# Non-local attention on one core: first context load in three pieces, x in two, column sums moved

## The chip, the cores and the metric

One core of a Trainium2 chip. The metric is the device time of one execution in microseconds, the median of three runs.

## What is computed

Sixteen batches; x and ctx are 16 x 512 x 1024 in fp32, the inner width is 256. The names below are shortened, the inputs' prefix is left out.

```python
g_x     = conv1x1(g_w, g_b, ctx).transpose(0, 2, 1)
theta_x = conv1x1(theta_w, theta_b, x).transpose(0, 2, 1)
phi_x   = conv1x1(phi_w, phi_b, ctx)
W  = einsum('bnc,bcm->bnm', theta_x, phi_x) / phi_x.shape[-1]
y  = einsum('bnm,bmc->bnc', W, g_x).transpose(0, 2, 1)
wy = conv1x1(w_w, w_b, y)
wy = bn_gamma * (wy - bn_mean) * rsqrt(bn_var + 1e-5) + bn_beta
return wy + x
```

## The kernel before

There is no softmax, so the kernel reorders the products: per batch it makes the Gram matrix of ctx (512 x 512), T = Gram times phi, Q = T times Z (Z is g times the scaled w, made once), theta of x, and the output as Q times theta. Every fp32 operand is split into a high and a low fp32r part, and each product is three matmuls (high by high, high by low, low by high).
VectorE transposes the ctx chunks (eight of 128 positions for a batch), ScalarE rounds the high part, GpSimd subtracts for the low part, and TensorE takes a chunk once both exist. The chunks, the high parts of x and the sums over ctx of the next batch are made while TensorE works on the present one.
Batch 0 has nothing ahead of it: its ctx comes in two halves of 1 MB, each as four transfers of 256 KB on the queues of SyncE and ScalarE, and the weights and x follow in the same queues. TensorE runs 14 warm-up matmuls until then. In batch 0 alone the sums over ctx go through a matmul with ones (column_sums), between the first and the second block of T.

Of the kernel before, what the change touches and what calls it, by code (L numbers as in the profile page):

```python
# [23 lines left out]
P = 128  # L24
# [3 lines left out]
def xattn_kernel(nc, x, ctx_in, theta_w, theta_b, phi_w, phi_b, g_w, g_b, w_w, w_b,  # L28
                 bn_gamma, bn_beta, bn_mean, bn_var, out):
    B, C, N = x.shape  # L30
    CI = theta_w.shape[0]
    KC = C // P
# [42 lines left out]
    DVE_MOVES = [(a, d) for a in range(4) for d in range(4) if (a, d) not in ACT_MOVES]  # L75
    T_BANK = [0, 1, 2, 0]
    Q_BANK = [1, 2]
# [8 lines left out]
    with ExitStack() as ctx:  # L86
# [3 lines left out]
        def sem(name):  # L90
            return ctx.enter_context(nc.semaphore(name))
# [84 lines left out]


        VECTORS = (w_b, bn_beta, bn_mean, theta_b, phi_b, g_b)

        def load_first_ctx(eng, parts, half):  # L180
            src = ctx_in[0].rearrange("(k q) (a n) -> a q k n", q=32, a=QT)
            cols = slice(half * (QN // 2), (half + 1) * (QN // 2))
            for a in parts:
                eng.dma_start(ctx_sb[32 * a:32 * a + 32, :, cols], src[a][:, :, cols]).then_inc(in_first[half], 16)

# [20 lines left out]
        TP_BANK = [wbank[1], wbank[2], wbank[0], wbank[3]]  # L206
        S_BANK = wbank[3]
        Z_BANK = [wbank[1], wbank[2], wbank[4], wbank[0]]
        ZB_BANK = wbank[3]
# [9 lines left out]
        in_w4 = sem("in_w4")  # L219
        in_ctx = [sem(f"in_ctx{h}") for h in range(2)]  # L220
        in_x = [sem(f"in_x{p}") for p in range(2)]
        stored = sem("stored")
# [5 lines left out]
        zb_done, zb_taken = sem("zb_done"), sem("zb_taken")  # L228
        in_first = [sem(f"in_first{h}") for h in range(2)]
        first_lo = sem("first_lo")  # L230
# [59 lines left out]
        def first(b):  # L290
            return isinstance(b, int) and b == 0

        def batches(eng, body):

            body(0, 0, 0, True, True)
            body(1, 0, 1, True, True)
            with eng.Fori(1, B // 2 - 1) as t:
                body(2 * t, t, 0, True, True)
                body(2 * t + 1, t, 1, True, True)
            body(B - 2, B // 2 - 1, 0, True, False)  # L300
            body(B - 1, B // 2 - 1, 1, False, False)
# [5 lines left out]
        def _(sp):  # L307
# [7 lines left out]
            def load_x(b, par):  # L315
                sp.dma_start(x_sb[par][:, :, :], x[b].rearrange("(m p) n -> p m n", p=P)).then_inc(in_x[par], 16)

            sp.dma_start(norm_rows[KC:2 * KC, :], bn_var.rearrange("(m p) -> m p", p=P)).then_inc(in_norm, 16)
            load_first_ctx(sp, (0, 1), 0)
            load_first_ctx(sp, (0, 1), 1)  # L320
            load_vectors(sp, range(0, 3))
            sp.dma_start(w_nat, w_w.rearrange("(m p) c -> p m c", p=P)).then_inc(in_w1, 16)
            load_x(0, 0)
            sp.dma_start(theta_nat, theta_w.rearrange("(k p) c -> p k c", p=P)).then_inc(in_w4, 16)
            sp.dma_start(phi_nat[:, :, :], phi_w.rearrange("(k p) c -> p k c", p=P)).then_inc(in_w3, 16)
            sp.dma_start(g_nat, g_w.rearrange("(k p) c -> p k c", p=P)).then_inc(in_w2, 16)
            sp.dma_start(bp_row[:, :], phi_b.partition_broadcast(P)).then_inc(in_bp, 16)
            sp.wait_ge(ctxT_made, RING)
# [41 lines left out]
        def _(pool):  # L370
# [41 lines left out]
            def prep_ctx(b):  # L412
                for c in range(CH):
                    if c == RING:
                        add_halves(b)
                    if c == RING + 2:
                        add_folded(b)
                    pool.wait_ge(ctxT_hi_made, CH * b + (c + 1))
                    lo_part(b, c, ctxT_lo_made)

            def prep_x(b, par):
                for k in range(KC):
                    pool.wait_ge(x_hi_made, KC * b + (k + 1))
                    nc.gpsimd.tensor_tensor(x_lo[:, k, :], x_sb[par][:, k, :], f(x_hi[:, k, :]),  # L424
                                            ALU.subtract).then_inc(x_lo_made, 1)
# [21 lines left out]
        def _(act):  # L447
            def hi(dst, src, sem_):
                nc.scalar.activation(dst, src, ACT.Copy).then_inc(sem_, 1)  # L449
# [5 lines left out]
            def prep_x(b, half, par):  # L455
                act.wait_ge(in_x[par], 16 * half + 16)
                for k in range(KC):
                    hi(x_hi[:, k, :], x_sb[par][:, k, :], x_hi_made)
# [22 lines left out]
            def fold_half(b):  # L481
                act.wait_ge(half_added, b)
                nc.scalar.activation(fold_sum[0:32, :], half_sum[32:64, :], ACT.Copy).then_inc(fold_moved, 1)
# [15 lines left out]

            act.dma_start(norm_rows[0:KC, :], bn_gamma.rearrange("(m p) -> m p", p=P)).then_inc(in_norm, 16)  # L500
            load_first_ctx(act, (2, 3), 0)
            act.wait_ge(ident_done, 2)
            nc.scalar.activation(tmp[:, 7, :], ident[:, 0:KC], ACT.Sqrt)
            load_first_ctx(act, (2, 3), 1)
            act.wait_ge(vec_step, 1)
# [17 lines left out]
            def first_x_hi(k):  # L523
                hi(x_hi[:, k, :], x_sb[0][:, k, :], x_hi_made)
# [9 lines left out]

            act.wait_ge(in_x[0], 16)
            first_x_hi(0)
# [6 lines left out]
            for g, dst in enumerate((wt_hi[:, 0:2, :], wt_hi[:, 2:4, :], wp_hi[:, 0:2, :], wp_hi[:, 2:4, :])):  # L543
                act.wait_ge(tp_turned, g + 1)
                hi(dst, TP_BANK[g][:, :].rearrange("p (k c) -> p k c", k=2), tp_hi_made)
            first_x_hi(2)
            first_gram_hi(0)
# [8 lines left out]
            def body(b, half, par, nxt, nxt2):  # L556
# [60 lines left out]
                for k in range(KI):  # L617
                    act.wait_ge(q_taken, KI * b + (k + 1))
                    hi(q_hi[:, k, :], gbank[Q_BANK[k]][:, :], q_hi_made)
                if first(b):  # L620
                    sum_ctx(1, range(NK - 3, NK))
                    move_half(1)
                if nxt:
                    fold_half(b + 1)
                theta(1)
                next_hi(6)
                next_hi(7)
                if nxt:
                    prep_x(b + 1, half + (1 if par else 0), 1 - par)
                    sum_columns(b + 1)  # L630
                if nxt2:
# [6 lines left out]
        def _(dve):  # L638
# [32 lines left out]
            nc.vector.tensor_scalar(scale[:, :], r0, 1.0 / N, None, ALU.mult).then_inc(scale_made, 1)  # L671
            for h in range(2):
                dve.wait_ge(in_first[h], 16 * QT)
                for c in range(RING):
                    transpose_chunk(0, h * RING + c)
            dve.wait_ge(vec_turned, 1)
# [91 lines left out]
            def body(b, half, par, nxt, nxt2):  # L768
# [68 lines left out]
                for r, m in enumerate(T_ORDER):  # L837
                    dve.wait_ge(t_done, KC * b + (r + 1))
                    nc.vector.scalar_tensor_tensor(out=stage[:, r * CI:(r + 1) * CI], in0=bp_row[:, :],  # L839
                                                   scalar=s_col[:, m:m + 1],  # L840
                                                   in1=gbank[T_BANK[r]][:, 0:CI],
                                                   op0=ALU.mult, op1=ALU.add).then_inc(t_taken, 1)
                    if r > 0:
                        t_lo_part(r - 1)
# [66 lines left out]
        def _(pe):  # L911
# [63 lines left out]
            def body(b, half, par, nxt, nxt2):  # L975
# [11 lines left out]
                if first(b):  # L987
                    for c in range(CH):
                        s_chunk(c)
                        if c == RING:  # L990
                            turn_vectors()
                        pe.wait_ge(first_lo, c + 1)
                        for i in range(KC):
                            ins = mm(FIRST_M_BANK[i][:, :], hi_of(c, i), ctxT_lo[:, c, :], c == 0, c == CH - 1)
                            if i == KC - 1:
                                ins.then_inc(gram_chunk, 1)
                            elif c == CH - 1:
                                ins.then_inc(m_done, 1)
# [68 lines left out]
                def t_block(r):  # L1067

                    m = T_ORDER[r]
                    dst = gbank[T_BANK[r]][:, 0:CI]  # L1070
                    order = sorted(range(KC), key=lambda j: (j, m) not in HELD)
# [24 lines left out]
                pe.wait_ge(gram_lo_made, 3 * b + 3)  # L1096
                t_block(0)
                if first(b):
                    pe.wait_ge(zb_taken, 1)
                    column_sums()  # L1100
                t_block(1)
                t_block(2)
                pe.wait_ge(t_taken, KC * b + 1)
                t_block(3)
                if first(b):
                    theta(1, (0, 1))

                pe.wait_ge(t_taken, KC * b + 3)
                for r, j in enumerate(T_ORDER):
# [78 lines left out]
```

## Time and profile before

| what | us |
|---|---|
| time, median of 3 runs (749.09 to 749.34) | 749.16 |
| profiled execution: its time / its span | 749.25 / 747.4 |
| TensorE busy in the span | 739.8 |
| VectorE / ScalarE / GpSimd busy | 584.3 / 489.9 / 334.9 |
| chain that ended last, share of TensorE | 97% |
| last warm-up matmul ends | 8.1 |
| first ctx half: VectorE starts on it | 7.92 |
| first Gram matmul / first one with a low part | 9.44 / 10.72 |

Times in the trace count from the start of the span; the granted clock of TensorE is 1.00 throughout, and the difference of time and span is outside the trace. A timeline row gives the start, the busy time and how many instructions it stands for.

### The profile page before, as it was taken

The page shows a single profiled execution, that of the slowest core. Times are in us where ns is not written, and L with a number is a line of the kernel's source. Part 1 is how long each engine was busy: PE and PEld are TensorE (multiplying, and loading weights), DVE is VectorE, ACT ScalarE, POOL GpSimd, SP SyncE. Part 2 cuts the span into 40 slices and gives each one's busy share as a digit, 9 for nine tenths or more (in the row PEclk, how much of TensorE's full clock was granted, in tenths as well). Part 3 has the DMA queues.
Part 4 walks back from the last instruction along what each step waited for, and adds up shares of the span by engine and source line. Part 5 has one row for each costly group of instructions (what it writes and reads, how often), then busy time and mean ns, then how long its engine had stood idle before and what let it go on. Part 6 is the DMA issues. An engine that isn't in the chain of part 4 may idle for free.

```text
span 747.4 us, 12831 instructions
## 1 busy us (share of the span) xinstructions
PE 739.8 (99%) x3795; PEld 637.0 (85%) x3795; DVE 584.3 (78%) x1296; ACT 489.9 (66%) x1341; POOL 334.9 (45%) x239
## 2 busy tenths in 40 slices
PE   7999999999999999999999999999999999999998
PEld 6687988889888888888889888888888889888886
DVE  3887878868787787888868788787887868788685
ACT  4666775766857576775766857576775767857441
POOL 5947152462615527163462615527163462615500
PEclk9999999999999999999999999999999999999999
DMA  9927466182754709366182653708356182650202
GB/s 271 197 104 171 181 114 240 40 211 102 149 203 79 252 20 229 122 112 239 33 215 103 142 209 74 245 32 219 132 112 239 28 213 110 133 219 9 119 1 114
DMA packets 89980, 107.18 MB, mean 143 GB/s; under 512 B 4426, under 2 KB 70884, under 8 KB 89956
## 3 DMA queue, kind: packets, MB, share of 16 engines
q1 hardware_dynamic: 87824, 105.83, 49.1%
q10 hardware_dynamic: 2132, 1.05, 0.7%
q8 instruction: 12, 0.20, 0.1%
q14 instruction: 12, 0.10, 0.0%
HBM read 73.28 MB, written 33.59 MB: 143 GB/s over the span
## 4 chain that ended last, share of the span: by engine, by line
PE 97%; DMA 1%; DVE 1%; ACT 0%; POOL 0%; issue 0%; ACTq 0%; DVEq 0%
PE wbank L913 50%; PE gbank L913 46%; PE wbank L959 1%; DMA ctx_sb<-in_ctx_dram 1%; PE wbank L937 0%; PE wbank L965 0%; DVE gbank L875 0%; DVE th_lo L811 0%; ACT room L472 0%; POOL ctxT_lo L379 0%; PE wbank L949 0%; DVE ctxT L655 0%; ACT th_hi L601 0%; PE wbank L1090 0%; ACT ctxT_hi L449 0%
## 5 line engine op out<-in xcount | busy, mean ns | idle before, releaser
L379 POOL TENSOR_TENSOR ctxT_lo<-ctxT,ctxT_hi 128x512 fp32r<-128x512 f32 x124 | 160.4, 1319 | 286.8 <-ACT ctxT_hi L449 286.8
L424 POOL TENSOR_TENSOR x_lo<-x_sb,x_hi 128x1024 fp32r<-128x1024 f32 x60 | 142.5, 2407 | 0.0
L564 ACT ACTIVATE mt<-stage 32x224 fp32r<-32x224 f32 (+1 forms) x210 | 70.2, 334 | 98.0 <-DVE stage L701 93.6
L903 DVE SCALAR_TENSOR_TENSOR x_sb<-wbank,const,x_sb 128x512 f32<-128x512 f32 x110 | 77.5, 747 | 69.6 <-PE wbank L913 69.6
L472 ACT ACTIVATE room<-ctx_sb 128x256 f32<-128x256 f32 x240 | 96.3, 403 | 21.1 <-issue 21.1
L913 PE MATMUL gbank<-ctxT_lo,ctxT_hi 128*128 128x512 f32 x360 | 84.0, 389 | 0.0
L913 PE MATMUL gbank<-z_hi,mt 128*128 128x512 f32 x256 | 81.6, 390 | 0.0
L655 DVE STREAM_TRANSPOSE ctxT<-ctx_sb 128x512 f32<-128x512 f32 x124 | 78.7, 683 | 2.6 <-DMA ctx_sb<-in_ctx_dram 2.6
L913 PE MATMUL wbank<-x_hi,wt_hi 128*128 128x512 f32 x256 | 79.6, 392 | 0.0
L913 PEld LDWEIGHTS gbank<-ctxT_lo,ctxT_hi 128*128 128x128 f32 x360 | 67.6, 188 | 14.0
L913 PE MATMUL wbank<-x_lo,wt_hi 128*128 128x512 f32 x256 | 79.0, 390 | 0.0
L913 PE MATMUL wbank<-x_hi,wt_lo 128*128 128x512 f32 x256 | 78.9, 389 | 0.0
L283 DVE CAST mt<-stage 32x224 fp32r<-32x224 f32 (+1 forms) x270 | 67.7, 251 | 8.5
L449 ACT ACTIVATE ctxT_hi<-ctxT 128x512 fp32r<-128x512 f32 x124 | 69.9, 627 | 5.5 <-DVE ctxT L655 5.1
L913 PE MATMUL wbank<-th_hi,q_hi 128*128 128x512 f32 (+1 forms) x226 | 72.3, 387 | 0.3 <-DVE th_lo L811 0.3
L913 PE MATMUL wbank<-th_lo,q_hi 128*128 128x512 f32 (+1 forms) x226 | 72.2, 387 | 0.0
L913 PE MATMUL wbank<-th_hi,q_lo 128*128 128x512 f32 (+1 forms) x226 | 72.2, 387 | 0.0
L913 PEld LDWEIGHTS gbank<-ctxT_hi 128*128 128x128 f32 x392 | 64.0, 188 | 3.5 <-issue 1.7
L913 PE MATMUL gbank<-ctxT_hi 128*128 128x384 f32 (+1 forms) x392 | 64.7, 317 | 1.3 <-ACT ctxT_hi L449 1.3
L449 ACT ACTIVATE mt<-stage 128x256 fp32r<-128x256 f32 x64 | 26.8, 419 | 56.8 <-DVE stage L839 56.8
L449 ACT ACTIVATE x_hi<-x_sb 128x1024 fp32r<-128x1024 f32 x64 | 62.6, 1055 | 0.5 <-DMA x_sb<-in_x_dram 0.5
L913 PEld LDWEIGHTS wbank<-x_lo,wt_hi 128*128 128x128 f32 x256 | 48.1, 188 | 10.2
(137 smaller groups left out, 1528.0 us busy)
## 6 DMA issues: line engine op xcount, KB each, us to landing
x_sb<-in_x_dram SPq DMA_DIRECT2D x16, 2048.0 KB, 7.8
out_dram<-x_sb SPq DMA_DIRECT2D x63, 512.0 KB, 4.7
ctx_sb<-in_ctx_dram SPq DMA_DIRECT2D x124, 256.0 KB, 4.6
s_row<-s_dram SPq DMA_DIRECT2D x15, 256.0 KB, 3.5
ctx_sb<-in_ctx_dram ACTq DMA_DIRECT2D x4, 256.0 KB, 7.2
x_sb<-in_L_xattn_w_w_dram SPq DMA_DIRECT2D x1, 512.0 KB, 9.2
stage<-in_L_xattn_theta_w_dram SPq DMA_DIRECT2D x1, 512.0 KB, 14.6
phi_nat<-in_L_xattn_phi_w_dram SPq DMA_DIRECT2D x1, 512.0 KB, 13.7
```

The lines of the kernel that those rows point to most:

```text
L283: return eng_copy(turned_home[32 * d:32 * d + 32, lo:hi_, 32 * a:32 * a + 32], turned_here[32 * a:32 * a + 32, lo:hi_, 32 * d:32 * d + 32])
L379: nc.gpsimd.tensor_tensor(ctxT_lo[:, c, :], turned_ctx(b, c), f(ctxT_hi[:, c, :]), ALU.subtract).then_inc(sem_, 1)
L424: nc.gpsimd.tensor_tensor(x_lo[:, k, :], x_sb[par][:, k, :], f(x_hi[:, k, :]), ALU.subtract).then_inc(x_lo_made, 1)
L449: nc.scalar.activation(dst, src, ACT.Copy).then_inc(sem_, 1)
L472: nc.scalar.activation(SUM_ROOMS[k % len(SUM_ROOMS)], ctx_sb[:, k, :], ACT.Copy, accum_out=quarter_sum[:, k:k + 1]).then_inc(ctx_summed, 1)
L564: return nc.scalar.activation(dst, src, ACT.Copy)
L655: nc.vector.transpose(turned_ctx(b, c).rearrange("p (k q) -> p k q", q=32), ctx_sb[:, :, 32 * c:32 * c + 32]).then_inc(ctxT_made, 1)
L903: nc.vector.scalar_tensor_tensor(out=x_sb[par][:, m, cols], in0=OUT_BANK[m][h][:, :], scalar=const[:, m:m + 1], in1=x_sb[par][:, m, cols], ...
L913: return nc.tensor.matmul(dst, lhsT, rhs, start=start, stop=stop, skip_group_check=True)
L959: ins = nc.tensor.matmul(Z_BANK[j][:, :], g_nat[:, k, j * P:(j + 1) * P], wsT[:, k, :], start=k == 0, stop=k == KI - 1)
```

## The change

The first context is loaded in three pieces of 64, 64 and 128 columns of each quarter, in place of two of 128. The loads of theta_w go ahead of x, and x of batch 0 is loaded in two halves with phi_w and g_w between them. In batch 0 column_sums comes behind T's third block, and turn_vectors one chunk later. The last three sums over the context of batch 1 (ScalarE) come behind theta, and two small adds of GpSimd for batch 1 behind the low parts of the context. T has four banks of its own in every batch, so the waits ahead of its third and fourth block and of Q differ.

```diff
--- before.py
+++ after.py
@@ -73,7 +73,6 @@
     ACT_LOW_MOVES = [(a, d) for a in (2, 3) for d in range(4) if a != d] + [(1, 0)]
     DVE_LOW_MOVES = [(a, d) for a in range(4) for d in range(4) if (a, d) not in ACT_LOW_MOVES]
     DVE_MOVES = [(a, d) for a in range(4) for d in range(4) if (a, d) not in ACT_MOVES]
-    T_BANK = [0, 1, 2, 0]
     Q_BANK = [1, 2]
     T_ORDER = [2, 3, 1, 0]
@@ -175,13 +174,15 @@
         bg_wide = zb_row[:, 0:KI * P].rearrange("p (k c) -> p k c", k=KI)
+
+        FIRST_PIECES = [(0, QN // 4), (QN // 4, QN // 2), (QN // 2, QN)]
         VECTORS = (w_b, bn_beta, bn_mean, theta_b, phi_b, g_b)
-        def load_first_ctx(eng, parts, half):
+        def load_first_ctx(eng, parts, piece):
             src = ctx_in[0].rearrange("(k q) (a n) -> a q k n", q=32, a=QT)
-            cols = slice(half * (QN // 2), (half + 1) * (QN // 2))
+            cols = slice(*FIRST_PIECES[piece])
             for a in parts:
-                eng.dma_start(ctx_sb[32 * a:32 * a + 32, :, cols], src[a][:, :, cols]).then_inc(in_first[half], 16)
+                eng.dma_start(ctx_sb[32 * a:32 * a + 32, :, cols], src[a][:, :, cols]).then_inc(in_first[piece], 16)
         def load_vectors(eng, which):
             for i in which:
@@ -205,6 +206,9 @@
         NORM_BANK = VEC_BANK = wbank[3]
         TP_BANK = [wbank[1], wbank[2], wbank[0], wbank[3]]
         S_BANK = wbank[3]
+
+        FIRST_T_BANK = [gbank[0], gbank[1], gbank[2], wbank[1]]
+        T_BANK = [gbank[0], wbank[3], wbank[1], wbank[2]]
         Z_BANK = [wbank[1], wbank[2], wbank[4], wbank[0]]
         ZB_BANK = wbank[3]
         LOW_BANK = [wbank[4], wbank[0]]
@@ -218,6 +222,7 @@
         in_w1, in_w2, in_w3, in_vec, in_bp = (sem(n) for n in ("in_w1", "in_w2", "in_w3", "in_vec", "in_bp"))
         in_w4 = sem("in_w4")
         in_ctx = [sem(f"in_ctx{h}") for h in range(2)]
+        in_first_x = [sem(f"in_first_x{h}") for h in range(2)]
         in_x = [sem(f"in_x{p}") for p in range(2)]
         stored = sem("stored")
         ident_done, ones_done, ident_r_made = sem("ident_done"), sem("ones_done"), sem("ident_r_made")
@@ -226,7 +231,7 @@
         in_norm, norm_turned = sem("in_norm"), sem("norm_turned")
         root_done, scale_made = sem("root_done"), sem("scale_made")
         zb_done, zb_taken = sem("zb_done"), sem("zb_taken")
-        in_first = [sem(f"in_first{h}") for h in range(2)]
+        in_first = [sem(f"in_first{h}") for h in range(3)]
         first_lo = sem("first_lo")
         first_x_lo, first_x_lo_pool = sem("first_x_lo"), sem("first_x_lo_pool")
         w_scaled, wide_made = sem("w_scaled"), sem("wide_made")
@@ -290,6 +295,12 @@
         def first(b):
             return isinstance(b, int) and b == 0
+        def t_bank(b, r):
+            return FIRST_T_BANK[r] if first(b) else T_BANK[r]
+
+        def second(b):
+            return isinstance(b, int) and b == 1
+
         def batches(eng, body):
             body(0, 0, 0, True, True)
@@ -315,15 +326,22 @@
             def load_x(b, par):
                 sp.dma_start(x_sb[par][:, :, :], x[b].rearrange("(m p) n -> p m n", p=P)).then_inc(in_x[par], 16)
+            def load_first_x(half):
+
+                ks = slice(half * (KC // 2), (half + 1) * (KC // 2))
+                sp.dma_start(x_sb[0][:, ks, :],
+                             x[0].rearrange("(m p) n -> p m n", p=P)[:, ks, :]).then_inc(in_first_x[half], 16)
+
             sp.dma_start(norm_rows[KC:2 * KC, :], bn_var.rearrange("(m p) -> m p", p=P)).then_inc(in_norm, 16)
-            load_first_ctx(sp, (0, 1), 0)
-            load_first_ctx(sp, (0, 1), 1)
+            for piece in range(len(FIRST_PIECES)):
+                load_first_ctx(sp, (0, 1), piece)
             load_vectors(sp, range(0, 3))
             sp.dma_start(w_nat, w_w.rearrange("(m p) c -> p m c", p=P)).then_inc(in_w1, 16)
-            load_x(0, 0)
             sp.dma_start(theta_nat, theta_w.rearrange("(k p) c -> p k c", p=P)).then_inc(in_w4, 16)
+            load_first_x(0)
             sp.dma_start(phi_nat[:, :, :], phi_w.rearrange("(k p) c -> p k c", p=P)).then_inc(in_w3, 16)
             sp.dma_start(g_nat, g_w.rearrange("(k p) c -> p k c", p=P)).then_inc(in_w2, 16)
+            load_first_x(1)
             sp.dma_start(bp_row[:, :], phi_b.partition_broadcast(P)).then_inc(in_bp, 16)
             sp.wait_ge(ctxT_made, RING)
             load_ctx(1, 0)
@@ -411,15 +429,19 @@
             def prep_ctx(b):
                 for c in range(CH):
-                    if c == RING:
+                    if c == RING and not second(b):
                         add_halves(b)
-                    if c == RING + 2:
+                    if c == RING + 2 and not second(b):
                         add_folded(b)
                     pool.wait_ge(ctxT_hi_made, CH * b + (c + 1))
                     lo_part(b, c, ctxT_lo_made)
             def prep_x(b, par):
                 for k in range(KC):
+                    if k == 0 and second(b):
+                        add_halves(b)
+                    if k == KC - 1 and second(b):
+                        add_folded(b)
                     pool.wait_ge(x_hi_made, KC * b + (k + 1))
                     nc.gpsimd.tensor_tensor(x_lo[:, k, :], x_sb[par][:, k, :], f(x_hi[:, k, :]),
                                             ALU.subtract).then_inc(x_lo_made, 1)
@@ -453,7 +475,7 @@
                 hi(ctxT_hi[:, c, :], turned_ctx(b, c), ctxT_hi_made)
             def prep_x(b, half, par):
-                act.wait_ge(in_x[par], 16 * half + 16)
+                act.wait_ge(in_x[par], 16 * half + 16 * par)
                 for k in range(KC):
                     hi(x_hi[:, k, :], x_sb[par][:, k, :], x_hi_made)
@@ -499,9 +521,10 @@
             act.dma_start(norm_rows[0:KC, :], bn_gamma.rearrange("(m p) -> m p", p=P)).then_inc(in_norm, 16)
             load_first_ctx(act, (2, 3), 0)
+            load_first_ctx(act, (2, 3), 1)
             act.wait_ge(ident_done, 2)
             nc.scalar.activation(tmp[:, 7, :], ident[:, 0:KC], ACT.Sqrt)
-            load_first_ctx(act, (2, 3), 1)
+            load_first_ctx(act, (2, 3), 2)
             act.wait_ge(vec_step, 1)
             nc.scalar.activation(tmp[:, 1, :], tmp[:, 0, :], ACT.Sqrt).then_inc(root_done, 1)
             load_vectors(act, range(3, 6))
@@ -532,7 +555,7 @@
                 act.wait_ge(z_done, j + 1)
                 hi(z_hi[:, j, :], Z_BANK[j][:, :], z_hi_made)
-            act.wait_ge(in_x[0], 16)
+            act.wait_ge(in_first_x[0], 16)
             first_x_hi(0)
             first_x_hi(1)
             for i in range(KC):
@@ -543,6 +566,7 @@
             for g, dst in enumerate((wt_hi[:, 0:2, :], wt_hi[:, 2:4, :], wp_hi[:, 0:2, :], wp_hi[:, 2:4, :])):
                 act.wait_ge(tp_turned, g + 1)
                 hi(dst, TP_BANK[g][:, :].rearrange("p (k c) -> p k c", k=2), tp_hi_made)
+            act.wait_ge(in_first_x[1], 16)
             first_x_hi(2)
             first_gram_hi(0)
             first_gram_hi(1)
@@ -617,16 +641,18 @@
                 for k in range(KI):
                     act.wait_ge(q_taken, KI * b + (k + 1))
                     hi(q_hi[:, k, :], gbank[Q_BANK[k]][:, :], q_hi_made)
+                if nxt and not first(b):
+                    fold_half(b + 1)
+                theta(1)
                 if first(b):
                     sum_ctx(1, range(NK - 3, NK))
                     move_half(1)
-                if nxt:
-                    fold_half(b + 1)
-                theta(1)
                 next_hi(6)
                 next_hi(7)
                 if nxt:
                     prep_x(b + 1, half + (1 if par else 0), 1 - par)
+                    if first(b):
+                        fold_half(1)
                     sum_columns(b + 1)
                 if nxt2:
                     sum_ctx(b + 2, range(0, NK // 2))
@@ -669,10 +695,10 @@
             chain(nc.vector.tensor_tensor(r2, r0, r4, ALU.mult))
             chain(nc.vector.tensor_tensor(r0, r2, gamma_, ALU.mult))
             nc.vector.tensor_scalar(scale[:, :], r0, 1.0 / N, None, ALU.mult).then_inc(scale_made, 1)
-            for h in range(2):
-                dve.wait_ge(in_first[h], 16 * QT)
-                for c in range(RING):
-                    transpose_chunk(0, h * RING + c)
+            for piece, (a, z) in enumerate(FIRST_PIECES):
+                dve.wait_ge(in_first[piece], 16 * QT)
+                for c in range(a // 32, z // 32):
+                    transpose_chunk(0, c)
             dve.wait_ge(vec_turned, 1)
             nc.vector.tensor_copy(vec_cols[:, :], VEC_BANK[:, 0:3 * KC + 3 * KI]).then_inc(vec_taken, 1)
@@ -838,7 +864,7 @@
                     dve.wait_ge(t_done, KC * b + (r + 1))
                     nc.vector.scalar_tensor_tensor(out=stage[:, r * CI:(r + 1) * CI], in0=bp_row[:, :],
                                                    scalar=s_col[:, m:m + 1],
-                                                   in1=gbank[T_BANK[r]][:, 0:CI],
+                                                   in1=t_bank(b, r)[:, 0:CI],
                                                    op0=ALU.mult, op1=ALU.add).then_inc(t_taken, 1)
                     if r > 0:
                         t_lo_part(r - 1)
@@ -987,7 +1013,7 @@
                 if first(b):
                     for c in range(CH):
                         s_chunk(c)
-                        if c == RING:
+                        if c == RING + 1:
                             turn_vectors()
                         pe.wait_ge(first_lo, c + 1)
                         for i in range(KC):
@@ -1067,7 +1093,7 @@
                 def t_block(r):
                     m = T_ORDER[r]
-                    dst = gbank[T_BANK[r]][:, 0:CI]
+                    dst = t_bank(b, r)[:, 0:CI]
                     order = sorted(range(KC), key=lambda j: (j, m) not in HELD)
                     for n, j in enumerate(order):
                         if (j, m) not in HELD and (order[n - 1], m) in HELD:
@@ -1095,17 +1121,20 @@
                     theta(1, (0, 1))
                 pe.wait_ge(gram_lo_made, 3 * b + 3)
                 t_block(0)
+                t_block(1)
+                if not first(b):
+                    pe.wait_ge(th_lo_made, NT * b + 1)
+                t_block(2)
                 if first(b):
                     pe.wait_ge(zb_taken, 1)
                     column_sums()
-                t_block(1)
-                t_block(2)
-                pe.wait_ge(t_taken, KC * b + 1)
+                pe.wait_ge(th_lo_made, NT * b + (1 if first(b) else NH))
                 t_block(3)
                 if first(b):
                     theta(1, (0, 1))
-                pe.wait_ge(t_taken, KC * b + 3)
+                if first(b):
+                    pe.wait_ge(t_taken, 3)
                 for r, j in enumerate(T_ORDER):
                     pe.wait_ge(t_lo_made, KC * b + (r + 1))
                     for k in range(KI):
```

## Rows read from the trace of the kernel before

**Rows 1.** Timeline from 12.8 us: start, busy us, engine, line, operation, count.

```profile
12.82 2.49 DVE L655 STREAM_TRANSPOSE x_sb<-ctx_sb 128x512 f32<-128x512 f32 x4 [2.41 <-DMA ctx_sb<-in_ctx_dram]
...
14.37 5.06 POOL L379 TENSOR_TENSOR ctxT_lo<-x_sb,ctxT_hi 128x512 fp32r<-128x512 f32 x4
...
17.16 1.20 PE L913 MATMUL wbank<-ctxT_lo,ctxT_hi 128*128 128x512 f32 x4
```

**Rows 2.** DMA view: 13 to 18 us (first line) and 25 to 31 us (second).

```profile
DMA packets 523, 2.02 MB, mean 404 GB/s; under 512 B 14, under 2 KB 16, under 8 KB 523
...
DMA packets 2546, 1.28 MB, mean 213 GB/s; under 512 B 78, under 2 KB 2545, under 8 KB 2545
```

**Rows 3.** Waits of TensorE in the whole span: us, times, longest.

```profile
PE gbank L913 <- ACT ctxT_hi L449: 1.3, 1, 1.3
PE wbank L913 <- POOL ctxT_lo L379: 0.5, 1, 0.5
PE wbank L913 <- DVE th_lo L811: 0.3, 1, 0.3
```

## The prediction

> TensorE bounds the kernel: it is busy for 739.8 of 747.4 us, and the later batches show no wait of it, so only the first 60 us can move. There it waits 1.3 us for the first high part of the context, 0.5 us for the first low part, and 0.3 us for theta's low part, which stands behind three context sums on ScalarE [rows 3]. Moving the sums should take away the 0.3 us. The smaller first piece could take away at most 1.3 + 0.5 = 1.8 us, as the warm-up matmuls last until 8.1 us anyway.
>
> But the pieces of 64 columns are packets of 256 B in place of 512 B: 6144 packets for the first context in place of 4096. Packets of 512 B took 6 us x 16 / 2546 = 37.7 ns on their engine, packets of 4 KB 5 us x 16 / 523 = 153 ns [rows 2]; the line through both has 21 ns that do not depend on size. 2048 more packets then cost 2048 x 21 ns / 16 = 2.7 us, less where two queues overlap, say 2.3. The last piece arrives at 12.8 + 2.3 = 15.1 us in place of 12.8. From its arrival to the end of its first low part is 14.37 + 5.06 / 4 - 12.82 = 2.8 us, so TensorE can take the fifth chunk at 17.9; before it did so at 17.2, or 17.0 without turn_vectors, which the change puts one chunk later [rows 1]. What the first piece wins is lost again there: +0.9 us, less the 0.3 us of theta, is +0.6 us.
>
> The new order of x and the weights keeps both ahead of their use, column_sums moves with slack on both sides, and T's own banks change no wait that shows; these are worth 0.
>
> The strongest way to the other side is that small packets cost by their bytes, so that the last piece is on time and the first chunk starts about 1.5 us earlier: with the 0.3 us that is 747.4 us.
>
> I predict 749.8 us, between 747.5 and 751.6; faster by over 0.2% 0.22, within 0.2% 0.5, slower by over 0.2% 0.28.

## The result: 748.08 us, and the profile after

| what | before | after |
|---|---|---|
| time, median (12 runs each, taken together) | 749.28 | 748.08 |
| ratio after / before, 95% interval | | 0.9981 (0.9973 to 0.9989) |
| profiled execution: its time / its span | 749.25 / 747.4 | 747.87 / 746.1 |
| TensorE busy | 739.8 | 739.7 |

By the medians the changed kernel is faster by 1.2 us (0.16%); by the ratio, which counts all executions, it is 0.19%, and the interval leaves out 1. A few executions of the kernel before are longer (750.94 us in these 12; 750.4 to 751.4 us in the sets of the experiments, there at a granted clock of 0.997 or 0.998 over the span), which the ratio counts in full and the median hardly. TensorE's busy time is the same within 0.1 us, so the gain is waiting that went. These are its waits in the whole span after the change (us, times, longest), to be held against [rows 3]; the first one, for a small load ahead of the warm-up matmuls, was 2.5 us before:

```profile
PE wbank L944 <- DMA x_sb<-in_L_xattn_bn_var_dram: 2.4, 1, 2.4
PE wbank L939 <- POOL ctxT_lo L397: 0.5, 1, 0.5
PE gbank L939 <- ACT ctxT_hi L471: 0.2, 1, 0.2
PE wbank L939 <- DVE q_lo L895: 0.2, 1, 0.2
```

The wait for the first high part fell from 1.3 to 0.2 us and the one for theta's low part is gone; a wait for Q's low part is new. Before, the first matmuls with a low part stood at 10.72 us:

```profile
10.72 1.20 PE L913 MATMUL wbank<-ctxT_lo,ctxT_hi 128*128 128x512 f32 x4 [0.46 <-POOL ctxT_lo L379]
```

The timeline of the first chunks after the change, of which the lines of 12.47, 13.92 and 15.28 us answer to [rows 1]:

```profile
6.23 0.17 DVE L697 TENSOR_SCALAR scale<-tmp 128x4 f32<-128x4 f32 x1
6.30 1.30 DVE L681 STREAM_TRANSPOSE ctxT<-ctx_sb 128x512 f32<-128x512 f32 x2
...
9.10 1.19 PE L939 MATMUL wbank<-ctxT_lo,ctxT_hi 128*128 128x512 f32 x4 [0.46 <-POOL ctxT_lo L397]
...
12.47 2.49 DVE L681 STREAM_TRANSPOSE x_sb<-ctx_sb 128x512 f32<-128x512 f32 x4 [2.91 <-DMA ctx_sb<-in_ctx_dram]
...
13.92 5.05 POOL L397 TENSOR_TENSOR ctxT_lo<-x_sb,ctxT_hi 128x512 fp32r<-128x512 f32 x4 [1.12 <-ACT ctxT_hi L471]
...
15.28 1.20 PE L939 MATMUL wbank<-ctxT_lo,ctxT_hi 128*128 128x512 f32 x4
```

The last piece is there at 12.47 us, not at the 15.1 us of the prediction, and TensorE takes the fifth chunk at 15.28 us. The first low part of that chunk is ready at 13.92 + 5.05 / 4 = 15.18 us, only just in time. VectorE starts on the first piece at 6.30 us, straight behind its work on the root of bn_var + eps and with no wait for the data: that work, and not the load, now stands ahead of the first chunk.

Read from the start times of TensorE's groups in both traces, the gain is won at the start and then changes four times:

| start of, us | before | after | difference |
|---|---|---|---|
| first matmul with a low part | 10.72 | 9.10 | -1.62 |
| transposes of w | 22.75 | 21.20 | -1.55 |
| transposed blocks added to the Gram matrix | 25.29 | 23.98 | -1.31 |
| theta, first part | 34.67 | 33.36 | -1.31 |
| theta, second part | 47.23 | 45.91 | -1.32 |
| first output of batch 0 | 58.17 | 57.20 | -0.97 |
| output matmuls that need theta's last low parts | 61.37 | 60.09 | -1.28 |
| end of the span | 747.4 | 746.1 | -1.3 |

The DMA view from 2.5 to 6.5 us shows why the pieces came on time. Before:

```profile
DMA packets 1912, 0.95 MB, mean 239 GB/s; under 512 B 48, under 2 KB 1912, under 8 KB 1912
```

After, in the same 4 us:

```profile
DMA packets 3772, 0.94 MB, mean 235 GB/s; under 512 B 3772, under 2 KB 3772, under 8 KB 3772
```

Twice the packets move nearly the same bytes: 4 us x 16 / 1912 = 33.5 ns for one of 512 B, 4 us x 16 / 3772 = 17.0 ns for one of 256 B.

### The profile page after: what moved, and what is told of

It is laid out like the page before. It is cut to its first block, busy times and chain, and to the rows that moved or that the text cites. A ratio compares the mean times of both kernels' runs of the same rounds, so it can differ in the third digit from the quotient of the medians.

```text
span 746.1 us, 12821 instructions
## 1 busy us (share of the span) xinstructions
PE 739.7 (99%) x3795; PEld 636.5 (85%) x3795; DVE 583.8 (78%) x1296; ACT 489.6 (66%) x1341; POOL 334.6 (45%) x239
## 4 chain that ended last, share of the span: by engine, by line
PE 97%; ACT 1%; DVE 1%; ACTq 0%; issue 0%; POOL 0%; DVEq 0%
PE wbank L939 59%; PE gbank L939 37%; PE wbank L985 1%; ACT room L494 1%; ACTq L185 0%; PE wbank L963 0%; DVE mt L860 0%; PE wbank L991 0%; ACT ctxT_hi L471 0%; POOL ctxT_lo L397 0%; DVE stage L865 0%; PE wbank L975 0%; DVE q_lo L895 0%; DVE room L844 0%; PE wbank L1116 0%
```

## The experiments

Each is timed against the kernel before on the chip it ran on: the first four on one chip (before: 749.42 us, 32 executions), the last two on another (749.30 us, 21 executions).

### The three pieces alone

```diff
--- before.py
+++ three pieces alone
+        FIRST_PIECES = [(0, QN // 4), (QN // 4, QN // 2), (QN // 2, QN)]
-            cols = slice(half * (QN // 2), (half + 1) * (QN // 2))
+            cols = slice(*FIRST_PIECES[piece])
...
-            for h in range(2):
-                dve.wait_ge(in_first[h], 16 * QT)
-                for c in range(RING):
-                    transpose_chunk(0, h * RING + c)
+            for piece, (a, z) in enumerate(FIRST_PIECES):
+                dve.wait_ge(in_first[piece], 16 * QT)
+                for c in range(a // 32, z // 32):
+                    transpose_chunk(0, c)
```

> The kernel before with the first context in three pieces and nothing else of the change. Theory A (the earlier first piece is the whole gain, and the rest of the change only keeps it): first matmul with a low part at 9.1 us in place of 10.7, as in the changed kernel; then part of it is lost behind it, because x stands ahead of theta's weights and the vectors are wanted earlier; the wait of 0.3 us for theta's low part near 60 us stays. Time 0.6 to 1.2 us under the kernel before. Rival B (the gain comes mainly from the moved sums, the T banks and the load order): under 0.4 us of gain.

Measured: 749.56 us, ratio 1.0000 (0.9991 to 1.0009). The first matmul with a low part started at 9.37 us, so the early start is there, and nothing of it reached the end. Theory A's 0.6 to 1.2 us did not come; the time is in rival B's range, though neither expected the whole early start to be lost. The profiled execution was the longest of the eleven (751.93 us), so its sizes are not typical, but its waits show a place that can take the gain (waits of TensorE):

```profile
PE wbank L939 <- DVE x_sb L753: 1.7, 1, 1.7
PE wbank L915 <- POOL ctxT_lo L380: 0.8, 2, 0.5
PE wbank L915 <- DVE th_lo L813: 0.3, 1, 0.3
```

And on its timeline, the row of work that ends in the first of them:

```profile
19.48 2.01 ACT L450 ACTIVATE x_hi<-x_sb 128x1024 fp32r<-128x1024 f32 x2 [0.74 <-DMA x_sb<-in_x_dram]
...
20.58 4.56 DVE L741 TENSOR_TENSOR x_lo<-x_sb,x_hi 128x1024 fp32r<-128x1024 f32 x2 [4.46 <-ACT x_hi L450]
25.06 1.27 DVE L753 COPY x_sb<-wbank 128x512 f32<-128x512 f32 x2
```

x arrives, ScalarE makes its high parts, VectorE the low parts, and only then copies w's transposed block out of the PSUM bank that phi's transposes need.

### The changed kernel with two pieces

```diff
--- after.py
+++ two pieces
-        FIRST_PIECES = [(0, QN // 4), (QN // 4, QN // 2), (QN // 2, QN)]
+        FIRST_PIECES = [(0, QN // 2), (QN // 2, QN)]
...
-            load_first_ctx(act, (2, 3), 1)
...
-            load_first_ctx(act, (2, 3), 2)
+            load_first_ctx(act, (2, 3), 1)
```

> The changed kernel with the first context in two pieces again. Theory A: first matmul with a low part back at 10.7 us; what is left of the gain is the wait near 60 us that the moved sums take away, 0 to 0.4 us under the kernel before. Rival B: 0.9 us or more of the gain stays.

Measured: 749.56 us, ratio 0.9999 (0.9990 to 1.0008). The first low part is used at 10.73 us, as before. Without the small first piece nothing of the gain is left, so rival B falls. With the run before this shows that the gain needs both, the small piece and something of the rest. The 0.3 us of theta's low part is gone here too, and is paid back by a new wait of TensorE for the copy of w:

```profile
PE gbank L938 <- ACT ctxT_hi L471: 0.7, 1, 0.7
PE wbank L938 <- POOL ctxT_lo L397: 0.5, 1, 0.5
PE wbank L962 <- DVE x_sb L776: 0.4, 1, 0.4
```

By the timeline that one comes from turn_vectors: TensorE transposes the vectors one chunk later, at 18.52 us in place of 17.00, and ScalarE needs them before it starts on x.

### The last piece split in two

```diff
--- after.py
+++ four pieces
-        FIRST_PIECES = [(0, QN // 4), (QN // 4, QN // 2), (QN // 2, QN)]
+        FIRST_PIECES = [(i * QN // 4, (i + 1) * QN // 4) for i in range(4)]
...
             load_first_ctx(act, (2, 3), 2)
+            load_first_ctx(act, (2, 3), 3)
```

> The changed kernel with the last piece of 128 columns split in two of 64, so 8192 packets of 256 B for the first context in place of 4096 of 256 B and 2048 of 512 B. If a packet has a fixed cost of 21 ns, as the prediction had it, 2048 more packets bring the last columns 2.7 us later: VectorE starts on chunk 7 near 16.5 us, GpSimd and TensorE wait, and the time is 1 to 2 us over the changed kernel. If packets of 256 B cost half of one of 512 B, the last columns come at 12.5 to 13 us as before, and the time is within 0.3 us of the changed kernel.

Measured: 751.09 us, ratio 1.0013 (1.0004 to 1.0022). VectorE starts on the last two chunks at 12.96 us (near 16.5 was the other forecast): the packets do cost by their bytes. The time is over the changed kernel's all the same, which I did not expect, and the timeline says why:

```profile
4.64 0.20 ACT L526 ACTIVATE tmp<-ident 128x4 f32<-128x4 f32 x1
5.66 1.25 ACTq L185 DMA_DIRECT2D ctx_sb<-in_ctx_dram  x1
6.95 0.20 ACT L530 ACTIVATE tmp<-tmp 128x4 f32<-128x4 f32 x1 [2.11 <-issue]
...
8.54 2.48 DVE L682 STREAM_TRANSPOSE ctxT<-ctx_sb 128x512 f32<-128x512 f32 x4
...
12.96 1.30 DVE L682 STREAM_TRANSPOSE x_sb<-ctx_sb 128x512 f32<-128x512 f32 x2 [0.75 <-DMA ctx_sb<-in_ctx_dram]
```

ScalarE itself issues the loads, and the square root of bn_var + eps stands behind them in its program. Two more issues, the last of 1.25 us, put it at 6.95 us. VectorE works on that root ahead of its first transpose, which so starts at 8.54 us in place of 6.30, though the data is there. TensorE waited 2.1 us for the first high part, and its granted clock was 0.83 from 10 to 20 us, after that wait (1.00 in the kernels before and after). Seven of its ten executions, at a granted clock of 0.997 or 0.998 over the span, took 750.94 to 751.40 us; the three at 1.00 took 749.59 to 750.15, so the late start alone costs some 1.5 to 2 us against the changed kernel's 748.08 and the clock about 1 us more. The whole time of this run does not price the packets; the arrival at 12.96 us does.

### The column sums back behind T's first block

```diff
--- after.py
+++ column sums early
                 t_block(0)
+                if first(b):
+                    pe.wait_ge(zb_taken, 1)
+                    column_sums()
                 t_block(1)
...
                 t_block(2)
-                if first(b):
-                    pe.wait_ge(zb_taken, 1)
-                    column_sums()
```

> The changed kernel with the column sums of batch 0 again between T's first and second block. If their new place costs time (VectorE starts on T later, ScalarE's context sums end later, and the high part of Q waits behind them), TensorE's wait of 0.2 us (0.3 with the restart) for Q's low part at 57 us vanishes and the time is 0.2 to 0.4 us under the changed kernel. If the new place is what spares a wait for the packed sums (they are ready at 40.9 us, the first block of T ends near 41.5 us), TensorE waits there and the time is the same or 0.1 to 0.3 us over it.

Measured: 747.77 us, ratio 0.9978 (0.9968 to 0.9987); the changed kernel's interval overlaps with it. TensorE's wait for Q's low part is gone, and no wait for the packed sums came. From the first theta to the first output it took 57.30 - 33.84 = 23.46 us, against 57.20 - 33.36 = 23.84 us after the change. The new place of the column sums costs some 0.4 us in the trace; in the time that is no more than likely.

### The changed kernel with x in front of theta's weights

```diff
--- after.py
+++ old order of the loads
-            sp.dma_start(theta_nat, theta_w.rearrange("(k p) c -> p k c", p=P)).then_inc(in_w4, 16)
             load_first_x(0)
+            load_first_x(1)
+            sp.dma_start(theta_nat, theta_w.rearrange("(k p) c -> p k c", p=P)).then_inc(in_w4, 16)
...
-            load_first_x(1)
```

> The changed kernel, but with all of x in front of theta's weights in the queue, as before. If the order of the loads is what keeps the gain of the first piece (x's high parts on ScalarE, its low parts and then the copy of w's turned block on VectorE stand in a row, and TensorE waits for that copy at 23 to 25 us), the high parts wait for x until 18.5 to 19.5 us in place of 18.1, TensorE waits 0.5 us or more for the copy, and the time is 0.4 to 1.0 us over the changed kernel. If the order is worth nothing, the time is within 0.2 us of the changed kernel, that is 1.2 us under the kernel before.

Measured: 748.30 us, ratio 0.9984 (0.9975 to 0.9993), which is not apart from the changed kernel's 0.9981. ScalarE started on x right behind its work on the vectors, with no wait for x. That is a weak test of the wait, because the last piece of the context came at 13.51 us in this profile, 1.0 us later than in the changed kernel's, so that ScalarE reached x at 19.16 us in place of 18.14. The time is the better witness: the 0.4 to 1.0 us over the changed kernel did not come. x is still loaded in two halves here, so only the order is tested.

### Pieces and order, without the moved sums and T's banks

```diff
--- before.py, with the three pieces
+++ and with the order of the loads
...
-            load_x(0, 0)
             sp.dma_start(theta_nat, theta_w.rearrange("(k p) c -> p k c", p=P)).then_inc(in_w4, 16)
+            load_first_x(0)
...
+            load_first_x(1)
...
-            act.wait_ge(in_x[0], 16)
+            act.wait_ge(in_first_x[0], 16)
...
+            act.wait_ge(in_first_x[1], 16)
```

> The kernel before with two parts of the change: the three pieces of the first context, and theta's weights ahead of x in two halves. The column sums, the context sums of batch 1 and T's banks stay as before. If pieces and order together are the main cause, the time is 0.8 to 1.2 us under the kernel before, and the wait of 0.3 us for theta's low part near 60 us stays. If the moved sums and T's banks are needed for it, the gain is under 0.5 us, and TensorE shows a wait for the packed sums or for T near 41 to 48 us.

Measured: 748.52 us, ratio 0.9986 (0.9977 to 0.9995). TensorE's waits in it:

```profile
PE wbank L924 <- POOL ctxT_lo L388: 0.8, 2, 0.5
PE wbank L924 <- ACT q_hi L458: 0.4, 1, 0.4
PE wbank L924 <- DVE th_lo L822: 0.3, 1, 0.3
```

and its chain of waits around T (start, us, what):

```profile
44.99 0.49 DVE stage L850
45.48 0.04 issue
45.52 1.70 PE gbank L924 x12
47.22 2.75 PE wbank L924 x12
```

TensorE came to the column sums before ScalarE had packed them (0.4 us), and to T's fourth block before VectorE had emptied the bank of the first. From the first to the second part of theta it took 47.06 - 33.53 = 13.53 us; before it was 12.56 and after 12.55. So in this profile 1.0 us of an early start is lost there without the moved sums and T's own banks; its execution took 749.07 us, 0.55 over the median, so a typical one loses less in all. Both theories of the expectation hold in part: the median gain is at the low end of the first, and the waits are those of the second.

## Why the prediction was wrong

Forecast were 749.8 us, 0.6 us slower, and at 0.5 no difference of over 0.2%. Measured were 748.08 us against 749.28, ratio 0.9981 (0.9973 to 0.9989): faster by 1.2 us. The direction was wrong. That the difference is within 0.2% and the time within the range of 747.5 to 751.6 is no merit of the mechanism, as the range was wide enough for the opposite one too. The main cause of the gain is the small first piece of the context: the first TensorE matmul with a low part starts 1.62 us earlier (9.10 us in place of 10.72), and with the context again in two pieces the changed kernel took 749.56 us, ratio 0.9999 (0.9990 to 1.0008) to the kernel before. The piece alone is not enough: added to the kernel before with nothing else it took 749.56 us, ratio 1.0000 (0.9991 to 1.0009). The other parts of the change keep the early start.

- **The bound and the prize: right.** TensorE bounds the kernel, and the first piece could win at most 1.3 + 0.5 = 1.8 us of waits at the start. The first low part is used 1.62 us earlier. In the two traces the wait for the first high part fell by 1.09 us, the wait for the first low part stayed at 0.46, and the warm-up matmuls ended at 7.58 us in place of 8.11. That earlier end is not what brought the start forward: with the column sums put back the warm-up lasted until 8.73 us, and the first low part was used at 9.14.
- **"6144 packets cost 2.7 us more": wrong, and the step that failed.** The prediction drew a line through the cost of 512 B and 4 KB packets and read 21 ns off it that do not depend on size. In the first 4 us of the context's load, packets of 256 B took 17.0 ns and packets of 512 B 33.5 ns, at 235 and 239 GB/s: half the bytes, about half the time. With the last piece also cut to 256 B packets the last columns were taken up at 12.96 us. The prediction had the last piece at 15.1 us and the fifth chunk on TensorE at 17.9; the chunk was there at 15.28 us. The last piece was at 12.47 us in the changed kernel's profile and at 12.97 to 13.51 in four other profiles with the three pieces, against 12.82 before and 13.01 with the context in two pieces. Those profiles also show that the piece is a close thing: in all four TensorE waited 0.3 to 0.5 us for the fifth chunk. The Trainium skill, "DMA: Bandwidth & Descriptors", section Specifications, gives 512 B as the least transfer for line rate; by that rule the small pieces should have been slower for their bytes, and this trace does not agree (235 against 239 GB/s). Its section "Why small descriptors are slow (HBM only)" has a fixed overhead of about 3 cycles on the 8 of a 256 B packet. By an estimate from it (8 of 11 cycles against 16 of 19) 256 B packets would run 14% slower for their bytes than 512 B ones; from 2.5 to 6.5 us the six profiles with 256 B packets show 228 to 237 GB/s and the two with 512 B packets 239 and 245, 4% apart on average. The rate for 512 B packets is itself far under the 404 GB/s of the 4 KB ones.
- **What stands between a line and its use.** Both points of the line were of packets larger than the new ones, and of different tensors; the new size lay outside them, where the line's constant decides. The other way that the prediction worked out, packets that cost by their bytes (747.4 us, with 0.22 for any gain of over 0.2%), had the right mechanism and too small a chance. It came out 0.7 us too fast, because it took the whole early start as kept.
- **The 0.3 us of theta's low part: right, but not kept in full; the column sums "with slack on both sides": wrong in the trace.** The wait for theta's low part is gone. A wait for Q's low part came in its place, since the column sums now stand behind T's third block: VectorE starts on T later (45.63 us in place of 44.51, though all of the work ahead of it is earlier), ScalarE's sums over the next context end later, and Q's high part stands behind them. First theta to first output took 23.84 us, and 23.46 us with the column sums put back alone. The time of that kernel was 747.77 us, ratio 0.9978 (0.9968 to 0.9987), which is not clearly apart from the full change.
- **"The new order and T's own banks are worth 0": half wrong.** They remove no wait of TensorE that the trace before shows, and with two pieces the changed kernel gains nothing. But they carry an earlier start. The three pieces alone gained nothing. Pieces and load order (theta's weights first, x in two halves), without the moved sums and T's banks, took 748.52 us, ratio 0.9986 (0.9977 to 0.9995): in its profile TensorE then reaches the column sums and T's fourth block too early for the other engines and loses 1.0 us between the two parts of theta. Pieces, sums, banks and the two halves of x with the old load order took 748.30 us, ratio 0.9984 (0.9975 to 0.9993), which is not apart from the full change. So with the rest in place the order is worth 0.2 us or nothing that these runs can show; beside the pieces alone it is worth, with the split of x, about 1 us.
- **Where 0.3 us of the 1.62 went.** After the change TensorE waits a little, 0.24 us between the transposes of w and the Gram blocks, because VectorE copies w's transposed block only behind the low parts of x.

What stays open is how the loss of the three pieces alone is shared out: its profile, of the longest of its executions, shows 1.7 us for the copy of w behind the late x, but no typical execution of it was profiled. Nor is it shown which of the moved sums, the later vectors, T's banks and the split of x keeps the gain, as no run takes them apart.

## What to carry to other kernels

A cost drawn from two packet sizes tells nothing safe outside them; where the change cuts packets to a size that the trace does not have, give the rate by bytes a full share of the chances. And a wait that is taken away at the head of a chain is kept only as far as every later meeting of engines has that much slack, so read the slack of each meeting (here the copy of w, the packed sums, the bank of T's first block, Q's high part) in the trace before, against the size of the gain. An engine that issues loads delays its own computing by the issues: ScalarE took the square root at 3.65 us before, at 4.73 with two more issues ahead of it, and at 6.95 with four more. A smaller first piece costs issue time where a chain starts on the same engine.

## What the runs showed of the hardware

- Packets of 256 B and of 512 B into 128 partitions, from two queues, moved bytes at nearly the same rate in the first 4 us of the load: 235 and 239 GB/s, and 228 to 237 against 239 and 245 over all eight profiles. Packets of 512 B from one queue ran at 213 GB/s in the kernel before (2546 packets, 1.28 MB, 25 to 31 us), although the rules of the Trainium skill, "DMA: Bandwidth & Descriptors", section "Rules for kernel authors", hold that spreading over queues does not help the bandwidth. The two stretches with 512 B packets are of one kernel but of different moments, so this is a reading and not a test.
- The granted clock of TensorE fell after waits of 1.7 and 2.1 us: to 0.75 from 25 to 30 us with the three pieces alone, and to 0.83 from 10 to 20 us with four pieces. After the wait of 1.3 us in the profiled execution of the kernel before it stayed at 1.00. The columns of the stretch's line are its bounds, length, the busy time of TensorE, its weight loads, VectorE, ScalarE and GpSimd, the granted clock, the DMA share and GB/s. With the three pieces alone:

```profile
25.00:30.00 5.00, 4.11 (x18) 2.60 (x19) 5.00 (x10) 2.31 (x4) 4.76 (x4) 0.75 1.22 214
```

With four pieces:

```profile
10.00:20.00 10.00, 9.94 (x44) 8.61 (x44) 3.52 (x6) 5.70 (x11) 10.00 (x9) 0.83 1.12 342
```

These are averages between the full 2.4 GHz and the lower level of 1.2 GHz. Such a wait cost more than its own length: in the profile with the three pieces the 16 matmuls that make Z took 8.78 us, and 7.08 after the change.
- The last piece of the context, 1 MB, was taken up at 12.47 to 13.51 us in the five profiles with the three pieces, so it differed by up to 1.0 us from execution to execution and kernel to kernel. That is as much as the times of the changed kernel differ (747.63 to 748.61 us).
